# Look-ups of a tile spread over sixteen points, the choice of picks in two halves, and destinations tested for rising

## The diff under test

In the third stage the eight points of a tile at which look-up and node work is put between picks become sixteen, one per four picks. TensorE asks for one head at a time (`ASK_AT`) and VectorE looks it up one point later (`LOOK_AT`), after that point's picks, so that eight picks lie between the two in program order. ScalarE copies x2n into the output buffer at point 8 (of 16), before at the fourth head. `finish` works on four heads at a time and is called twice, after points 6 and 13; GpSimd waits for the first half of the indices before pick 0 and for the second before pick 32. In the first stage the count of equal destinations (`doubles`) is replaced by a test whether each row's destination is below the next row's; the old count runs only if that fails (`resolve`). If it holds, the scatter takes its indices straight from `dsti`.

```diff
+                def rising():
+                    dve.wait_ge(c_idx, 48)
+                    dve.tensor_copy(dstf[:, :], dsti[:, :]).then_inc(n_sx, 1)
+                    dve.tensor_copy(dnf[0:R - 1, :], dstn[0:R - 1, :]).then_inc(n_sx, 1)
+                    dve.wait_ge(n_sx, 2)
+                    dve.tensor_tensor(falls[0:R - 1, :], dstf[0:R - 1, :], dnf[0:R - 1, :], ALU.is_ge).then_inc(n_sx, 1)
+                    dve.wait_ge(n_sx, 3)
+                    dve.tensor_reduce(cnts[0:R - 1, :], falls[0:R - 1, :], AX, ALU.add).then_inc(n_cs, 1)
...
-                    doubles(t)
...
-        with nc.If(two_of_a_node == 0):
+        with nc.If(not_rising == 0):
             edges(True)
         with nc.Else():
+            resolve()
             edges(False)
...
+        HH = HEADS // 2
+        GROUP = 4
+        GROUPS = PICKS // GROUP
+        ASK_AT = (1, 2, 3, 4, 7, 8, 9, 10)
+        LOOK_AT = (2, 3, 4, 5, 8, 9, 10, 11)
...
 # GpSimd
-                    wait_alone(pool, f_idx, t + 1)
                     for j in range(PICKS):
                         k = j % RING
+                        if j % (PICKS // 2) == 0:
+                            wait_alone(pool, f_idx, 2 * t + 1 + j // (PICKS // 2))
...
 # ScalarE
+                        if look and g == 8:
                             keep_x2(t + 1, 1 - s, i + s)
...
 # VectorE
-                    dve.wait_ge(f_top, tq * HEADS + HEADS)
-                    dve.tensor_copy(topf, topi)
-                    link(dve.tensor_tensor(comb4, top[:, :, 0, :].unsqueeze(3).to_broadcast(H3),
-                                           top[:, :, 1, :].unsqueeze(2).to_broadcast(H3), ALU.add))
-                    for h in range(HEADS):
+                    dve.wait_ge(f_top, tq * HEADS + (part + 1) * HH)
+                    dve.tensor_copy(topf[:, hs], topi[:, hs])
+                    link(dve.tensor_tensor(comb4[:, hs], top[:, hs, 0, :].unsqueeze(3).to_broadcast(H3),
+                                           top[:, hs, 1, :].unsqueeze(2).to_broadcast(H3), ALU.add))
+                    for h in heads:
...
-                        if look and 1 <= h <= 4:
-                            look_up_head(t + 1, 2 * h - 2)
-                            look_up_head(t + 1, 2 * h - 1)
-                        if node and h != 5:
-                            NODE_PARTS[h](t + 2)
-                        if h == 1 and (not static(t) or t > 0):
+                        if look and g in LOOK_AT:
+                            look_up_head(t + 1, LOOK_AT.index(g))
+                        if node and g in NODE_AT:
+                            NODE_AT[g](t + 2)
+                        if g == 3 and (not static(t) or t > 0):
                             output(t - 1, 1 - s)
-                        if look and h == 5:
-                            finish(t + 1, 1 - s)
+                        if look and g in (6, 13):
+                            finish(t + 1, 1 - s, int(g == 13))
...
 # TensorE
-                        if look and 1 <= h <= 4:
-                            for part in (queries, scores):
-                                part(t + 1, 2 * h - 2)
-                                part(t + 1, 2 * h - 1)
+                        if look and g in ASK_AT:
+                            queries(t + 1, ASK_AT.index(g))
...
+                        if look and g in ASK_AT:
+                            scores(t + 1, ASK_AT.index(g))
```

More of the change, by code:

```diff
@@ L84, in gnn_peer_kernel @@
         ones = sb("ones", [R, 128])
-        cnt = sb("cnt", [R, ET])
+        dstn = sb("dstn", [R, ET], i32)
         cnts = sb("cnts", [R, 1])
@@ L134, in gnn_peer_kernel @@
         zero, at = carve(at, R, D)
-        rows0, at = carve(at, 128, 2, CPT * R)
-        rows0 = rows0.bitcast(i32)
+        dnf, at = carve(at, R, ET)
+        falls, at = carve(at, R, ET)
         st, at = carve(at, R, 2, 6)
@@ L311, in _ @@
                         normal(t - 1)
-                dve.wait_ge(c_idx, 32)
-                dve.tensor_copy(dstf[:, :], dsti[:, :]).then_inc(n_sx, 1)
+                rising()
                 for t in range(NT):
@@ L318, in _ @@
                         normal(t + 2)
-                    doubles(t)
-                    if t == NT - 1:
-                        dve.wait_ge(n_dup, ET)
-                        dve.tensor_reduce(cnts[:, :], cnt[:, :], AX, ALU.add).then_inc(n_cs, 1)
                     keep_q(t)
-                dve.wait_ge(n_any, 1)
-                dve.tensor_scalar(shared[:, :], banks[0][0:1, 0:1], 1.0, None, ALU.min).then_inc(n_sh, 1)
+                    if t == 0:
+                        dve.wait_ge(n_any, 1)
+                        dve.tensor_scalar(shared[:, :], pq_bank(2, 1)[0:1, 0:1], 1.0, None, ALU.min).then_inc(n_sh, 1)
                 dve.wait_ge(n_sh, 1)
@@ L342, in _ @@
                         turn(t + 1)
+                    if t == 1:
+                        pe.wait_ge(n_cs, 1)
+                        pe.matmul(pq_bank(2, 1)[:, 0:1], ones[0:R - 1, :], cnts[0:R - 1, :],
+                                  start=True, stop=True).then_inc(n_any, 1)
+                    if t == 2:
+                        pe.wait_ge(n_sh, 1)
                     pe.wait_ge(n_xt, t + 1)
@@ L352, in _ @@
                     last.then_inc(n_mm, 1)
-                pe.wait_ge(n_cs, 1)
-                pe.wait_ge(n_xt, NT)
-                pe.matmul(banks[0][:, 0:1], ones[:, :], cnts[:, :], start=True, stop=True).then_inc(n_any, 1)
         LAG = 4
@@ L567, in step @@
                                 need(dve, e_sc[r], 16 * (t // 2 - 1 + 2 * i))
-                            dve.tensor_copy(six[:, k:k + 2], sidx[:, bass.ds(t + 4 * i, 2)]).then_inc(e_sci, 1)
+                            goal = dsti if plain else sidx
+                            dve.tensor_copy(six[:, k:k + 2], goal[:, bass.ds(t + 4 * i, 2)]).then_inc(e_sci, 1)
                     dve.wait_ge(c_cst2, 64)
@@ L608, in _, with resolve, doubles @@
                     run(pe, step)
-        two_of_a_node = nc.values_load(shared[:, :], min_val=0, max_val=1)
-        with nc.If(two_of_a_node == 0):
+        def resolve():
+            at = 0
+            rows0, at = carve(at, 128, 2, CPT * R)
+            rows0 = rows0.bitcast(i32)
+            dc, at = carve(at, R, CPT)
+            dd, at = carve(at, R, CPT)
+            mm, at = carve(at, R, CPT)
+            cnt, at = carve(at, R, ET)
+            hit, at = carve(at, R, 4, R)
+            n_rx = sem("n_rx")
+            with nc.Block() as block:
+                @block.sync
+                def _(sp):
+                    for t in range(NT):
+                        need(sp, n_dup, (t - 1) * CPT)
+                        sp.dma_start(rows0[:, t % 2, :],
+                                     dst_row[0:1, t * (CPT * R):(t + 1) * (CPT * R)]
+                                     .to_broadcast([128, CPT * R])).then_inc(n_row[t % 2], 16)
+                @block.vector
+                def _(dve):
+                    def doubles(t):
+                        need(dve, n_rx, t)
+                        dve.tensor_copy(dc[:, :], dstf[:, t * CPT:(t + 1) * CPT]).then_inc(n_dc, 1)
+                        dve.wait_ge(n_dc, t + 1)
+                        dve.wait_ge(n_row[t % 2], 16 * (t // 2 + 1))
+                        for k in range(CPT):
+                            need(dve, n_dup, t * CPT + k - 3)
+                            dve.scalar_tensor_tensor(
+                                hit[:, k % 4, :], rows0[0:R, t % 2, k * R:(k + 1) * R], dc[:, k:k + 1],
+                                before[0:R, 0:R], ALU.is_equal, ALU.mult,
+                                accum_out=cnt[:, t * CPT + k:t * CPT + k + 1]).then_inc(n_dup, 1)
+                        dve.tensor_scalar(dd[:, :], dc[:, :], -1.0, dummy[:, 0:1], ALU.mult, ALU.add).then_inc(n_dd, 1)
+                        dve.wait_ge(n_dup, (t + 1) * CPT)
+                        dve.wait_ge(n_dd, t + 1)
+                        dve.scalar_tensor_tensor(mm[:, :], cnt[:, t * CPT:(t + 1) * CPT], 0.0, dd[:, :],
+                                                 ALU.is_gt, ALU.mult).then_inc(n_m, 1)
+                        dve.wait_ge(n_m, t + 1)
+                        dve.tensor_tensor(sidx[:, t * CPT:(t + 1) * CPT], mm[:, :], dc[:, :], ALU.add).then_inc(n_rx, 1)
+                    for t in range(NT):
+                        doubles(t)
+                    dve.wait_ge(n_rx, NT)
@@ L810, in keep_x2, with exps @@
                     act.activation(xr[:, s, :], x2n, ACT.Copy).then_inc(f_xr, 1)
-                def exps(tq):
-                    act.wait_ge(f_fin, tq * FIN + 2)
-                    act.activation(ex, ex, ACT.Exp).then_inc(f_e, 1)
+                def exps(tq, part):
+                    act.wait_ge(f_fin, (2 * tq + part) * FIN + 2)
+                    v = ex[:, part * HH:(part + 1) * HH, :]
+                    act.activation(v, v, ACT.Exp).then_inc(f_e, 1)
                 def node_first(u):
@@ L835, in _ @@
```

(121 more changed lines are left out.)

26 lines of the change are left out of this document (5 added, 21 removed).

## The computation

```python
# layer 1: messages along edges, summed by destination
edge_feat = concat([x[src], x[dst], edge_attr])
h = mish(edge_feat @ W1 + b1)
messages = mish(h @ W2 + b2)
agg = segment_sum(messages, dst)           # dst is sorted
u = mish(concat([x, agg]) @ W3 + b3)
y = x + (u @ W4 + b4);  x = x + layernorm(y) * gamma + beta
# layer 2: 8 heads, 256 keys per half, 8 picks per head
q = (layernorm(x) @ Wq + bq).reshape(-1, 8, 128)
s1, s2 = q[..., :64] @ keys[:, 0].T, q[..., 64:] @ keys[:, 1].T
s1t, i1 = top_k(s1, 8);  s2t, i2 = top_k(s2, 8)
scores, best = top_k((s1t[..., :, None] + s2t[..., None, :]).reshape(..., 64), 8)
indices = take_along_axis(i1[..., :, None] * 256 + i2[..., None, :], best)
vals = relu(x . w_down[indices]) * softmax(scores)     # 64 picks per node
out = sum(vals * w_up[indices])
```

## The kernel as it stood

| what | us |
|---|---|
| median of three runs | 2006.23 |
| profiled execution, its own time | 2004.14 |
| its span in the trace | 2002.4 |
| TensorE busy | 1780.3 (89%) |
| VectorE busy | 1489.4 (74%) |
| GpSimd busy | 1360.4 (68%) |
| ScalarE busy | 1099.6 (55%) |
| the 170 comparisons of destinations (line 297), with VectorE | 47.2 |
| one finish on VectorE in the third stage | 1317.00 to 1327.82 |
| diagonals built (line 869) from 1140 to 1940 us | 549 |
| TensorE busy from 1140 to 1940 us, eight stretches | 723.2 |

### Profiler output for the unedited kernel

The page is one execution under the profiler, slowest core; times in us unless marked ns, Lnnn a source line. Parts: engine busy times, 40 slices in busy tenths (PEclk is TensorE's granted clock), DMA queues, the critical chain, the costliest instruction groups (busy, mean ns, idle before and its releaser), DMA issues.

```text
span 2002.4 us, 27124 instructions
## 1 busy us (share of the span) xinstructions
PE 1780.3 (89%) x5262; PEld 817.4 (41%) x5262; DVE 1489.4 (74%) x3846; ACT 1099.6 (55%) x1779; POOL 1360.4 (68%) x1186
## 2 busy tenths in 40 slices
PE   7868999999999999999479899989798979898887
PEld 3323444444444444444144454535353534354322
DVE  6865878888878888877166878777868786878865
ACT  1166999999999999999222333333233332333332
POOL 2065888888888888886117577767675767676775
PEclk9988999999999999999799999999899999999999
DMA  9786888888888888886219799989897999798998
GB/s 339 285 281 135 172 167 170 171 166 169 172 167 169 172 166 169 172 167 125 50 51 399 287 407 353 408 327 409 332 406 293 404 340 403 300 400 326 390 387 337
DMA packets 177610, 527.82 MB, mean 264 GB/s; under 512 B 22142, under 2 KB 33278, under 8 KB 176096
## 3 DMA queue, kind: packets, MB, share of 16 engines
q0 software_dynamic: 145600, 475.08, 76.4%
q1 hardware_dynamic: 29488, 47.25, 6.7%
q10 hardware_dynamic: 2416, 4.46, 0.6%
HBM read 465.94 MB, written 60.76 MB: 263 GB/s over the span
## 4 chain that ended last, share of the span: by engine, by line
PE 28%; DVE 9%; issue 7%; DMA 3%; POOL 2%; ACT 2%; DVEq 0%; POOLq 0%; ACTq 0%; SPq 0%
PE bank L1137 15%; PE bank L1034 4%; PE bank L1081 4%; PE bank L1093 4%; DMA wide<-in_w_du,w 2%; POOL wide L746 2%; DVE wide L1009 2%; PE bank L1028 1%; DVE wide L910 1%; DVE w L961 1%; DVE wide L968 1%; DVE wide L966 1%; DVE w L969 1%; DVE w L956 1%; DMA wide<-agg_d 1%
## 5 line engine op out<-in xcount | busy, mean ns | idle before, releaser
L746 POOL DMA_INDIRECT wide<-in_w_du,w x620 | 657.5, 1060 | 343.3 <-issue 143.4
L1137 PE MATMUL bank<-wide 128*128 128x512 f32 x1240 | 585.4, 621 | 85.9 <-ACT wide L869 81.8
L604 PE MATMUL bank<-w,wide 128*128 128x512 f32 x1360 | 622.0, 600 | 0.0
L1009 DVE SCALAR_TENSOR_TENSOR wide<-wide,w 128x512 f32<-128x512 f32 x620 | 435.9, 751 | 101.5 <-DMA wide<-in_w_du,w 90.4
L1137 PEld LDWEIGHTS bank<-wide 128*128 128x128 f32 x1240 | 234.9, 197 | 424.4 <-issue 218.0
L869 ACT ACTIVATE wide<-ident,w 128x128 f32<-128x128 f32 x640 | 232.8, 398 | 317.4 <-DVE wide L1009 305.6
L604 PEld LDWEIGHTS bank<-w,wide 128*128 128x128 f32 x1360 | 245.8, 191 | 308.6 <-issue 308.3
L464 POOL DMA_INDIRECT agg_d<-wide x170 | 289.6, 1704 | 67.8 <-issue 27.2
L450 POOL DMA_INDIRECT wide<-P_d,wide x170 | 204.8, 1205 | 136.6 <-DVE wide L536 85.8
L561 DVE SCALAR_TENSOR_TENSOR wide<-wide 128x1024 f32<-128x1024 f32 (+1 forms) x174 | 209.1, 1202 | 63.0 <-ACT wide L494 62.8
L491 ACT ACTIVATE wide<-wide 128x1024 f32<-128x1024 f32 (+1 forms) x174 | 179.4, 1031 | 97.7 <-DVE wide L522 89.6
(11 more groups left out here) (113 smaller groups left out, 1575.9 us busy)
## 6 DMA issues: line engine op xcount, KB each, us to landing
wide<-in_dst_row SPq DMA_DIRECT2D x10, 1088.0 KB, 10.0
wide<-in_w_du,w POOLq DMA_INDIRECT x620, 7.1
agg_d<-wide POOLq DMA_DIRECT2D x22, 256.0 KB, 18.9
wide<-in_ea_t SPq DMA_DIRECT2D x85, 64.0 KB, 3.4
wide<-in_x SPq DMA_DIRECT2D x20, 256.0 KB, 7.8
wide<-agg_d SPq DMA_DIRECT2D x20, 256.0 KB, 8.5
w1a<-in_W SPq DMA_DIRECT2D x4, 1024.0 KB, 11.5
wide<-P_d,wide POOLq DMA_INDIRECT x170, 4.4
```

Of the source, the lines that this page charges most:

```text
L604: last = pe.matmul(Wb[t % 2][0:R, :], hT[:, t % 2, k, 0:R], w2[:, k, :], start=(k == 0), stop=(k == KC - 1))
L746: pool.indirect_dma_start(out=ring[k], out_offset=None, in_=w_du, in_offset=bass.IndirectOffsetOnAxis(ap=idx[:, s, j:j + 1], axis=0), boun ...
L1009: dve.scalar_tensor_tensor(junk[:, j % 2, :], ring[j % RING][:, 0:D], prob[:, s, h, k:k + 1], xc[:, s, :], ALU.mult, ALU.mult, accum_out=i ...
L1137: pe.matmul(banks[s][0:R, :], dg[:, j % DSLOTS, 0:R], ring[j % RING][:, D:2 * D], start=(j == 0), stop=(j == PICKS - 1)).then_inc(f_pe, 1)
```

## Forecast, written ahead of the run

It took TensorE's own work, 84 us a tile, as the bound, near the gathers' 82 us, leaving tiles of about 86.5 us. From 2006 us it subtracted 68, 6 and 4, about 1928 us; expected 1930 us, range 1902 to 1962.

## Measured

New time over old: 1.0277, so slower.

The kernel after takes 2059.70 us (median of four runs, 2057.19 to 2061.81); the kernel before, run beside it, 2004.76 us. The ratio is 1.0277, 95% interval 1.0252 to 1.0302. The prediction was 1930 us, faster.

The account below looks back on a forecast made before the run.

Parts of the forecast that it names:

- the price of asking singly: Look-up loop: no cost forecast; single heads should take back part of VectorE's 62.4 us wait for scores.
- eight picks ahead: Look-up loop: the distance at which single heads are asked for before look-up, expected to shorten VectorE's wait for scores.
- The choice in halves: Look-up loop: the hole at the choice of the next tile nearly closes, 6.8 us a tile, 68 us over ten.
- eight ready diagonals: Look-up loop: eight picks of 0.89 us cover each half of the choice; the whole choice, 10.8 us, outlasts them.
- the size of the halves: Choice of the next tile: each half perhaps 6.5 us, costing VectorE some 2 us more per tile in fixed costs.
- the forecast 6.8 us: Look-up loop: gain per tile from nearly closing the hole at the choice, the tile falling to about 86.5 us.
- The rate of the gathers: Look-up loop: a tile gathers 33.6 MB, 82 us at 410 GB/s; gathers stop only in the hole at the choice.
- The tile's length: Look-up loop: 549 diagonals in 800 us are 8.6 tiles, so 93 us a tile, 84 us of it TensorE's own work.
- The first stage: Start of kernel: ends with TensorE's products, without the 4.20 us wait for the count; about 5 us less, perhaps 2 more.
- The further 4 us for the first tile's gathers: Start of the look-up loop: the first tile's gathers may begin some 4 us earlier.
- The rival: Look-up loop: VectorE waits for scores at each of eight look-ups, many small holes, 2012 us; slower given 0.03.

## Afterwards

### Why the prediction was wrong

**The main cause, which the prediction did not have.** The change asks for one head at a time: at seven of the eight points TensorE's queries of a head are followed at once by the scores of the same head, and between them ScalarE must copy the queries out of PSUM. Before, two heads were asked together, and the copy of the first ran under the queries of the second. The prediction put the price of asking singly at nothing, and even expected it to take back part of the 62.4 us that VectorE waited for scores. It looked at the distance between asking and look-up ("eight picks ahead"), which was eight picks in the kernel before too, and not at what stands between queries and scores. The cause is shown from both sides. With only this order changed in the kernel before, the kernel took 2068.95 us against 2004.42 us, 64.5 us more, the whole loss of 54.9 us and some above. With only the queries moved one head ahead in the kernel after, it took 1996.67 us against 2059.70 us, 63.0 us less. In the trace of the kernel after the scores wait 55 times 0.5 us for the copy in 800 us, two heads take 5.78 us of TensorE instead of 4.28 us, and the sum per tile is 3.7 us of waits, 2.3 us more in the scores and 0.9 us more in the queries, of 9.0 us by which a tile grew. TensorE was idle only 8.6 of 95.9 us in a tile before, so little could take this up. The mean granted clock, 0.963 in both kernels, does not explain the loss; within a tile, products at the lower of its two levels account for 1.2 of the 9.0 us.

The Trainium skill, "Perfetto Trace Analysis", section "Matmuls", says that independent matmul groups should rotate through PSUM banks so that the evacuation of one overlaps the next group's matmuls. The traces agree: both kernels rotate two banks for the queries, and two heads take 4.28 us where the second head's queries run beside the first one's copy, 5.78 us where the changed order leaves no such group beside it.

**The choice in halves.** This was the prediction's largest term, 68 us: a half of perhaps 6.5 us fits under eight ready diagonals, halves cost VectorE some 2 us a tile more, and the gap of TensorE at the choice nearly closes. It failed as well, apart from the asking: with the queries one head ahead the kernel took 1996.67 us, 8 us less than before, where the forecast was 1930 us. With the choice in halves as the only change of the loop, beside the new first stage, the kernel took 2009.09 us (halves after picks 32 and 56) and 2012.39 us (after 32 and 48), against 2004.42 and 2003.60 us, and its loop was 12 and 14 us longer. The term was mis-sized in two places.

The first is the size of the halves. In the kernel after the first half takes 9.4 us and the second 7.5 us in each of tiles 2 to 7, together 16.9 us where the whole choice took 10.8 us: 6.1 us more and not 2. VectorE's end of a first half:

```profile
1306.16 0.19 DVE L1003 SCALAR_TENSOR_TENSOR w<-w 128x32 int32<-128x32 f32 x1 [0.15 <-DVE w L1002]
1308.07 0.19 DVE L1007 TENSOR_REDUCE w<-w 128x4 f32<-128x32 f32 x1 [1.71 <-ACT w L842]
```

Here 1.71 us of it is a wait for ScalarE's exponentials. In ScalarE's order these stand behind the copy of queries that TensorE has not yet computed, so VectorE, which should run ahead, is held to TensorE's position. The same wait stood in both kernels with only the halves changed; with the queries one head ahead it was gone and a first half took 7.5 to 7.7 us. No run moved the exponentials alone.

The second is the eight ready diagonals: eight is the number of slots, not what VectorE has made ready. In the kernel before TensorE ran dry 5.4 us after VectorE stopped for the choice, not 7.1 us. And after a stop VectorE wins the lead back slowly, at 0.67 us a pick against TensorE's 0.87 us. With halves after picks 32 and 48 TensorE ran dry 3.0 us into a second half of 7.5 us. The gap before pick 48 shrank from 6.3 to 5.3 us a tile, and a new one of 1.7 us stood before pick 40. TensorE's time at 1.2 GHz rose from 7.3 to 9.3 us a tile, and the picks' products took 1.3 us more. In the whole change the waits for diagonals are 7.7 us a tile, before 8.2 us, so 0.5 us of the forecast 6.8 us was won.

**The rate of the gathers.** The prediction took 82 us a tile at 410 GB/s as a floor that TensorE and the gathers share, and the gap as the only time the gathers stand. That step is wrong too. The ring maps pick j to slot j modulo 24, and 64 is no multiple of 24: pick 0 takes slot 0, last used by pick 48 of the tile before. At a tile's start GpSimd can be only 16 picks ahead. From 1236 to 1244 us of the kernel after the gathers move 0 GB/s while TensorE is busy 8.00 of 8 us, so the gathers stand without any gap. GpSimd stands 8.3 us before pick 0 of a tile in the kernel before, and 11.6 us after. This did not set the outcome: from 1140 to 1940 us VectorE waited 66.8 us for gathered rows in the kernel before, and in the slower one not at all.

**The tile's length.** 93 us was taken from the count of diagonals in 800 us; between the starts of tiles 1 and 8 it is 95.9 us, of which TensorE works 87.3 us, not 84. The 800 us of the count reach into the last tile, which has no look-ups and is shorter. For the same reason a gain per tile counts nine times and not ten.

**What held.** The first stage: 5 to 7 us were forecast, and the edges start 8.9 us and the look-up loop 5.1 us earlier. The further 4 us for the first tile's gathers did not come: these start 23 us earlier (1020.9 us, before 1044.2 us), but the first product only 5.1 us, all terms together.

**The rival.** The prediction's way to a slower kernel (VectorE waiting at eight single look-ups) named a true symptom, 129.1 us against 62.4 us, and 2012 us as its price. But the same wait rises to 106.0 us when only the order of asking is changed with the look-up points of before. In the kernel after with its eight single look-up points it falls to 86.1 us, and the time to 1996.67 us, once queries run ahead. So the larger part of its rise is a consequence of TensorE being late, and eight single look-ups are not what made the kernel slower.

**What stays open.** Why asking in pairs at points 1, 4, 7 and 10 wins back only 31 us (2028.83 us) was not separated by a run; its trace shows VectorE waiting up to 12.4 us for a pair's scores, two of the four pairs looked up four picks after asking, and 12.2 us of a tile at 1.2 GHz. How much of the 14 us that the loop loses with halves alone is the wait for the exponentials was not separated either. The 1.1 us a tile for the node inputs was read from the trace alone.

### What to carry to other kernels

When work is spread into smaller pieces, look at what each pair of dependent steps had between them before: a split that gives every piece its own round trip to another engine costs that round trip each time on the busiest engine, here 0.75 to 0.94 us per head. Asking one piece ahead gives it back. A gap is closed by what is ready when it begins, measured in the trace, and not by the number of buffers. A block cut in two pays its fixed waits twice, and a step in it that waits for another engine is held by whatever stands ahead in that engine's order: here 9.4 and 7.5 us came out of 10.8 us.

### What the runs showed of the hardware

A round trip from TensorE to ScalarE and back is dear beside its copy: in the kernel after the queries' eight matmuls begin at 1227.37 us, the copy of 0.37 us begins at 1228.46 us and the scores at 1228.88 us. TensorE's idle time in this is 0.46 us, but a head costs 0.75 us more than in pairs: part of the loss stands in the profile as busy time of matmuls whose ends are modelled. Scores were 8.8 us a tile with heads in pairs and 11.1 us one by one, with the same 32 matmuls, and stayed 10.6 us with queries one head ahead. A reading of waits alone would have found 3.7 of the 9.0 us.

VectorE's dependent steps stand further apart where the program runs in its loop. In tiles 2 to 7, which are in the loop, a step of the choice that waits for the one before it begins after 0.15 us of idle time, in the tiles written out ahead of and behind the loop after 0.03 to 0.04 us. So the whole choice takes 10.8 us in the loop and 9.5 to 9.6 us outside it, a half without other waits 7.5 and 6.1 us, from the same operations. A duration read in a tile outside the loop is too short for the rest.
